# Half of a softmax's maximum subtractions moved from VectorE to ScalarE, in a four-stage attention pipeline with a new item order

## What was changed

Two of the four groups of heads on ScalarE.

For groups 1 and 3 (`B.d1`, `B.d3`) VectorE no longer subtracts. ScalarE writes `pw = mx - score`, in four activations of 128x128 per group, one for each head, with the head's maximum as the bias and -1.0 as the scale. The exponential of these groups takes its scale with the sign turned. VectorE's maximum now also waits until the same group of the tile before has been subtracted, since ScalarE reads `mx` on its own time. The item lists of all steps but step 0 are replaced by others that hold the same items; the list of the odd steps is shown as the example.

```diff
+def earlier_drained(eng, sems, st, name, j):
+    tile = earlier(st, j)
+    if tile is not None:
+        drained(eng, sems, tile[0], name, tile[1])
...
+                    if name in ("B.d1", "B.d3"):
+
+                        g = int(name[-1])
+                        bank, _ = st.ring(f"B.s{g}", j)
+                        act.wait_ge(b_max, b.tile(4, j, g + 1))
+                        for k in range(4):
+                            h = 4 * g + k
+                            last = nc.scalar.activation(pw[:, h, :], ring[:, bank, 128 * k:128 * k + 128], ACT.Identity,
+                                                        bias=mx[:, h:h + 1], scale=-1.0)
+                        last.then_inc(ring_drained[bank], 1)
...
                         nc.scalar.activation(pt[:, 4 * g:4 * g + 4, :].rearrange("r h t -> r (h t)"), r, ACT.Exp,
-                                             scale=float(HD0) ** -0.5).then_inc(ring_drained[bank], 1)
+                                             scale=(-1.0 if g % 2 else 1.0) * float(HD0) ** -0.5).then_inc(ring_drained[bank], 1)
...
                     if name in ("B.s0", "B.s1", "B.s2", "B.s3"):
                         g = int(name[-1])
                         dve.wait_ge(ring_filled[bank], fill)
+                        earlier_drained(dve, ring_drained, st, f"B.s{g}", j)
                         v.tensor_reduce(out=mx[:, 4 * g:4 * g + 4], in_=r.rearrange("t (h r) -> t h r", r=128),
                                         axis=AX.X, op=ALU.max).then_inc(b_max, 1)
-                    if name in ("B.d0", "B.d1", "B.d2", "B.d3"):
+                    if name in ("B.d0", "B.d2"):
...
     "odd": items("""
-        A.xT:0 B.s0:0 C.q0:0 B.d0:0 C.q1:0 A.qk:0 B.s1:0 A.rest:0 B.d1:0 B.lin0:0 B.lin1:0 B.lin2:0 A.vw:0
-        A.mid:0 B.s2:0 B.s3:0 B.d2:0 B.d3:0 C.q2:0 B.t0:0 A.lo:0 A.enc:0 C.q3:0 B.t1:0 B.t2:0 C.s0:0
...
+        L.load:0 A.xT:0 C.q0:0 B.lin0:0 B.s0:0 B.s1:0 B.d0:0 B.lin1:0 B.s2:0 C.q1:0 B.d1:0 B.d2:0 C.q2:0
+        A.qk:0 A.rest:0 A.enc:0 B.t0:0 K.vo:1 B.s3:0 B.s0:1 C.q3:0 A.emid:0 A.elo:0 C.s0:0 A.mid:0 A.lo:0
...
```

More of the change, by code:

```diff
@@ L102 @@
     1: items("""
-        A.xT:0 L.load:0 A.enc:0 A.qk:0 A.rest:0 A.w0:0 A.emid:0 A.mid:0 A.w1:0 A.elo:0 A.load:0 A.vw:0 A.lo:0
-        A.w2:0 A.rd:0 L.norm:0"""),
+        L.load:0 A.xT:0 A.qk:0 A.enc:0 A.emid:0 A.elo:0 A.rest:0 A.w0:0 A.vw:0 A.load:0 A.mid:0 A.lo:0 L.norm:0
+        A.w2:0 A.w1:0 A.rd:0"""),
     2: items("""
-        A.xT:0 A.qk:0 A.enc:0 P.v0:1 A.vw:0 A.emid:0 A.rest:0 A.elo:0 B.s0:0 B.s1:0 B.d0:0 P.v1:1 A.mid:0
-        B.d1:0 B.s2:0 B.t0:0 B.s3:0 B.t1:0 A.w0:0 B.d2:0 B.lin0:0 B.lin1:0 B.lin2:0 B.lin3:0 B.d3:0 A.load:0
@@ L108 @@
-        A.lo:0 B.s0:1 B.d0:1 A.w1:0 B.t2:0 B.s1:1 B.d1:1 B.t3:0 B.s2:1 B.s3:1 B.lpv:0 B.pv:0 A.w2:0
-        B.t0:1 B.d2:1 B.d3:1 B.o:0 B.norm:0 B.t1:1 B.t2:1 B.t3:1 P.k0:0 P.k1:0 B.cT:0 L.load:0 A.rd:0
-        B.pv:1 B.op:0 B.o:1 B.norm:1 B.xT:0 L.norm:1 P.v2:1 B.cT:1 P.v3:1 B.op:1 K.vo:1 K.kT:1 B.xT:1"""),
-    3: items("""
[L112 to L118, removed]
@@ L119 @@
-    "even": items("""
[L120 to L127, removed]
@@ L128 @@
-    "odd": items("""
-        A.xT:0 B.s0:0 C.q0:0 B.d0:0 C.q1:0 A.qk:0 B.s1:0 A.rest:0 B.d1:0 B.lin0:0 B.lin1:0 B.lin2:0 A.vw:0
-        A.mid:0 B.s2:0 B.s3:0 B.d2:0 B.d3:0 C.q2:0 B.t0:0 A.lo:0 A.enc:0 C.q3:0 B.t1:0 B.t2:0 C.s0:0
[L131 to L135, removed]
@@ L136 @@
-    16: items("""
[L137 to L143, removed]
@@ L144 @@
-    17: items("""
[L145 to L150, removed]
+        A.xT:0 A.qk:0 A.enc:0 P.v0:1 P.v1:1 P.v2:1 A.rest:0 B.s0:0 A.mid:0 B.s1:0 A.emid:0 B.d0:0 P.v3:1
@@ new lines @@
+        B.d1:0 B.s2:0 A.lo:0 A.vw:0 A.w1:0 B.t0:0 B.s3:0 A.elo:0 B.lin0:0 B.s0:1 B.d2:0 B.d3:0 A.w0:0
+        B.lin1:0 B.t1:0 B.t2:0 B.t3:0 B.d0:1 B.lin2:0 B.lin3:0 B.s1:1 B.d1:1 B.s2:1 B.s3:1 B.d2:1 B.d3:1
+        B.pv:0 B.lpv:0 B.t0:1 B.t1:1 P.k0:0 P.k1:0 A.w2:0 B.t2:1 B.t3:1 A.load:0 B.o:0 B.norm:0 L.norm:1
+        B.pv:1 L.load:0 B.cT:0 B.o:1 A.rd:0 B.norm:1 K.vo:1 K.kT:1 B.op:0 B.cT:1 B.xT:0 B.op:1 B.xT:1"""),
+    3: items("""
+        A.xT:0 B.s0:0 B.d0:0 C.q0:0 C.q1:0 B.s1:0 A.qk:0 A.rest:0 A.vw:0 B.lin0:0 A.enc:0 B.d1:0 B.s2:0
+        B.s3:0 C.q2:0 A.mid:0 B.d2:0 C.q3:0 B.d3:0 B.lin1:0 C.s0:0 A.emid:0 B.t0:0 B.s0:1 B.t1:0 A.w0:0
+        B.lin2:0 B.t2:0 C.d0:0 B.d0:1 A.lo:0 C.e0:0 A.elo:0 L.load:0 B.s1:1 B.t3:0 B.lin3:0 A.w1:0 B.s2:1
+        A.load:0 C.n0:0 B.d1:1 C.s1:0 C.d1:0 B.s3:1 B.pv:0 C.e1:0 C.n1:0 B.lpv:0 B.t0:1 B.d2:1 B.d3:1
+        C.p0:0 C.s0:1 B.o:0 B.norm:0 A.w2:0 C.p1:0 C.d0:1 C.e0:1 C.s1:1 B.t1:1 C.d1:1 B.t2:1 C.n0:1
+        K.vo:1 A.rd:0 C.e1:1 B.t3:1 C.n1:1 B.cT:0 C.y:0 L.norm:1 B.pv:1 C.p0:1 C.p1:1 B.op:0 B.o:1
+        C.fin:0 B.norm:1 C.y:1 B.cT:1 B.xT:0 B.op:1 K.kT:1 B.xT:1 C.fin:1"""),
@@ new lines @@
+    "even": items("""
+        A.xT:0 B.s0:0 B.d0:0 C.q0:0 B.s1:0 C.q1:0 A.qk:0 A.rest:0 B.t0:0 B.s2:0 B.d1:0 B.d2:0 A.enc:0
+        P.v0:1 C.q2:0 B.lin0:0 B.s3:0 B.s0:1 A.load:0 C.q3:0 C.s0:0 B.d3:0 A.emid:0 B.d0:1 A.elo:0 A.mid:0
+        A.w0:0 A.vw:0 B.t1:0 C.d0:0 C.e0:0 B.t2:0 B.t3:0 L.load:0 A.lo:0 B.s1:1 B.d1:1 C.n0:0 B.lin1:0
+        B.lin2:0 P.k0:0 B.s2:1 B.s3:1 B.lin3:0 B.pv:0 B.d2:1 C.s1:0 B.d3:1 B.t0:1 A.w1:0 C.d1:0 C.e1:0
+        P.v1:1 C.p0:0 C.n1:0 B.lpv:0 C.s0:1 C.d0:1 B.t1:1 B.t2:1 C.e0:1 B.t3:1 B.o:0 B.norm:0 C.p1:0
+        C.s1:1 C.d1:1 C.n0:1 B.cT:0 B.pv:1 C.e1:1 C.n1:1 B.op:0 B.o:1 B.norm:1 C.y:0 P.k1:0 B.cT:1
+        A.w2:0 C.p0:1 C.p1:1 B.xT:0 B.op:1 L.norm:1 A.rd:0 C.fin:0 P.v2:1 P.v3:1 K.vo:1 B.xT:1 C.y:1
+        K.kT:1 C.fin:1"""),
@@ new lines @@
+    "odd": items("""
+        L.load:0 A.xT:0 C.q0:0 B.lin0:0 B.s0:0 B.s1:0 B.d0:0 B.lin1:0 B.s2:0 C.q1:0 B.d1:0 B.d2:0 C.q2:0
+        A.qk:0 A.rest:0 A.enc:0 B.t0:0 K.vo:1 B.s3:0 B.s0:1 C.q3:0 A.emid:0 A.elo:0 C.s0:0 A.mid:0 A.lo:0
+        B.d3:0 B.d0:1 B.t1:0 C.d0:0 A.vw:0 A.w0:0 B.t2:0 B.t3:0 C.e0:0 B.s1:1 B.s2:1 B.lin2:0 B.lin3:0
+        C.n0:0 C.s1:0 C.d1:0 B.d1:1 B.pv:0 C.e1:0 A.load:0 B.lpv:0 B.d2:1 A.w1:0 C.n1:0 B.s3:1 C.p0:0
+        C.s0:1 B.o:0 B.d3:1 B.t0:1 C.d0:1 C.p1:0 C.e0:1 B.norm:0 C.s1:1 B.t1:1 B.t2:1 C.d1:1 C.e1:1
+        A.w2:0 C.n0:1 C.n1:1 B.t3:1 C.y:0 L.norm:1 B.pv:1 A.rd:0 B.cT:0 C.p0:1 C.p1:1 B.o:1 B.norm:1
+        C.fin:0 B.op:0 C.y:1 B.cT:1 K.kT:1 B.op:1 B.xT:0 B.xT:1 C.fin:1"""),
@@ new lines @@
+    16: items("""
+        A.xT:0 B.lin0:0 C.q0:0 B.s0:0 B.s1:0 C.q1:0 B.d0:0 B.s2:0 A.qk:0 A.enc:0 B.d1:0 B.d2:0 B.s3:0
+        A.rest:0 C.q2:0 P.v0:1 P.v1:1 B.d3:0 P.v2:1 C.q3:0 B.t0:0 B.lin1:0 B.lin2:0 B.lin3:0 A.emid:0 B.s0:1
+        A.mid:0 A.w1:0 B.t1:0 A.load:0 C.s0:0 B.d0:1 A.w0:0 C.d0:0 B.t2:0 B.s1:1 A.lo:0 B.t3:0 B.s2:1
+        A.elo:0 B.lpv:0 B.d1:1 C.e0:0 C.s1:0 B.s3:1 C.d1:0 P.v3:1 B.d2:1 C.n0:0 B.pv:0 P.k0:0 B.d3:1
+        C.e1:0 B.t0:1 A.w2:0 C.n1:0 B.t1:1 B.o:0 B.t2:1 B.t3:1 C.p0:0 C.s0:1 B.pv:1 C.d0:1 B.norm:0
+        K.vo:1 C.p1:0 C.s1:1 B.cT:0 B.o:1 C.e0:1 B.norm:1 C.d1:1 A.rd:0 C.n0:1 C.e1:1 C.n1:1 C.y:0
+        B.op:0 B.cT:1 P.k1:0 A.vw:0 C.p0:1 B.op:1 C.fin:0 C.p1:1 B.xT:0 B.xT:1 C.y:1 C.fin:1 K.kT:1"""),
@@ new lines @@
+    17: items("""
+        C.q0:0 C.q1:0 B.s0:0 B.s1:0 K.kT:1 B.s2:0 B.lin0:0 B.lin1:0 B.d0:0 B.d1:0 K.vo:1 B.d2:0 C.q2:0
+        C.q3:0 B.t0:0 B.lin2:0 B.s3:0 B.t1:0 C.s0:0 B.d3:0 B.lin3:0 B.t2:0 B.s0:1 C.d0:0 C.e0:0 B.s1:1
+        B.d0:1 B.s2:1 C.n0:0 B.t3:0 B.lpv:0 C.s1:0 C.d1:0 B.d1:1 B.pv:0 B.d2:1 C.e1:0 B.s3:1 B.d3:1
+        B.t0:1 C.n1:0 C.p0:0 C.s0:1 B.o:0 B.t1:1 B.t2:1 C.d0:1 B.norm:0 B.t3:1 C.p1:0 C.s1:1 B.cT:0
+        C.d1:1 C.e0:1 B.pv:1 B.o:1 C.e1:1 C.n0:1 C.n1:1 B.norm:1 B.op:0 C.y:0 B.cT:1 C.p0:1 C.p1:1
+        B.op:1 B.xT:0 B.xT:1 C.fin:0 C.y:1 C.fin:1"""),
@@ L151 @@
     18: items("""
-        C.q0:0 C.q1:0 C.q2:0 C.q3:0 C.s0:0 C.d0:0 C.s1:0 C.d1:0 C.e0:0 C.n0:0 C.e1:0 C.p0:0 C.n1:0
-        C.s0:1 C.d0:1 C.p1:0 C.s1:1 C.e0:1 C.d1:1 C.e1:1 C.n0:1 C.n1:1 C.y:0 C.fin:0 C.p0:1 C.p1:1
+        C.q0:0 C.q1:0 C.q2:0 C.q3:0 C.s0:0 C.d0:0 C.s1:0 C.d1:0 C.e0:0 C.n0:0 C.e1:0 C.n1:0 C.p0:0
+        C.s0:1 C.p1:0 C.d0:1 C.s1:1 C.e0:1 C.d1:1 C.e1:1 C.n0:1 C.n1:1 C.y:0 C.p0:1 C.p1:1 C.fin:0
         C.y:1 C.fin:1"""),
```

## The computation

```python
# layer 0, window part (linear part left out)
scores = jnp.einsum('bthd,bshd->bhts', q, k_win) * (1.0 / math.sqrt(hd))
allowed = (j <= i) & (j >= i - WINDOW)
scores = jnp.where(allowed, scores, jnp.finfo(scores.dtype).min)
probs = jax.nn.softmax(scores, axis=-1)
window_out = jnp.einsum('bhts,bshd->bthd', probs, v_win).reshape(B, T_dec, D_MODEL)
combined = jnp.concatenate([linear_out, window_out], axis=-1)
return residual + combined @ Wout
# layer 1
attn = jax.nn.softmax(scores1, axis=-1)
out = jnp.einsum('bhqk,bkhd->bqhd', attn, v).reshape(B, Sq, H * Dh) @ Wo
y = layernorm(x + out) * ln_gamma + ln_beta
```

## Baseline

| | before |
|---|---|
| time, median of 3 | 622.23 us |
| the profiled execution's own time | 622.62 us |
| its span in the trace | 620.8 us |
| busy: PE (TensorE) | 550.9 us (89%) |
| busy: DVE (VectorE) | 536.7 us (86%) |
| busy: ACT (ScalarE) | 373.4 us (60%) |
| busy: POOL (GpSimd) | 308.2 us (50%) |
| `B.d` subtractions on VectorE (L929) | 128 of 128x512 |

### One profiled run, no edit

How to read it: one execution, slowest core, us unless ns; L and a number is a source line. 1 busy time by engine, 2 the same in 40 slices (tenths; PEclk the granted TensorE clock), 3 DMA queues, 4 the chain that set the end, 5 groups by cost and what they waited for, 6 DMA issues and landing times.

```text
span 620.8 us, 16916 instructions
## 1 busy us (share of the span) xinstructions
PE 550.9 (89%) x6333; PEld 478.9 (77%) x6333; DVE 536.7 (86%) x1248; ACT 373.4 (60%) x761; POOL 308.2 (50%) x337
## 2 busy tenths in 40 slices
PE   2629899999999999999999999999999999999754
PEld 1617688788888888888878888888888887887653
DVE  2678798999899998989899998989899998979753
ACT  1306674758567665858576766757586756757421
POOL 2130454648363755557373646457473746365313
PEclk9659999999999999999999999999999999999958
DMA  6384958186825766295827664285828673660100
GB/s 213 100 91 96 129 101 112 50 118 152 103 73 73 118 117 96 75 108 136 113 62 101 132 104 73 74 105 139 107 62 114 142 94 78 94 89 2 27 17 10
DMA packets 149078, 58.98 MB, mean 95 GB/s; under 512 B 81286, under 2 KB 146566, under 8 KB 148998
## 3 DMA queue, kind: packets, MB, share of 16 engines
q1 hardware_dynamic: 148998, 57.90, 55.1%
HBM read 33.23 MB, written 16.25 MB: 80 GB/s over the span
## 4 chain that ended last, share of the span: by engine, by line
DVE 54%; PE 28%; issue 11%; POOL 4%; ACT 3%; DMA 0%; DVEq 0%; SPq 0%; POOLq 0%; ACTq 0%
DVE mx L922 9%; DVE pw L929 7%; PE ring L691 6%; DVE qT L960 5%; DVE mx L973 4%; PE ring L676 4%; DVE lsum L987 3%; DVE pex L980 3%; PE ring L614 3%; PE ring L683 3%; PE ring L623 2%; DVE lo L879 2%; POOL pex L1072 2%; DVE kb L841 2%; DVE zn L1007 1%
## 5 line engine op out<-in xcount | busy, mean ns | idle before, releaser
L1072 POOL TENSOR_TENSOR pex<-pex,rsum 128x512 f32<-128x512 f32 x64 | 66.0, 1042 | 149.8 <-DVE rsum L990 149.8
L800 ACT COPY qs<-ring 64x512 f32<-64x512 f32 x128 | 74.3, 580 | 24.2 <-PE ring L489 20.0
L1064 POOL TENSOR_TENSOR qs<-qs,sinT 128x512 f32<-128x512 f32 x60 | 76.8, 1280 | 20.5 <-ACT qs L800 20.5
L1067 POOL TENSOR_TENSOR qT<-qT,qs 128x512 f32<-128x512 f32 x60 | 78.2, 1303 | 13.0 <-DVE qT L960 6.0
L929 DVE TENSOR_TENSOR pw<-ring,mx 128x512 f32<-128x512 f32 x128 | 84.0, 675 | 0.5
L776 ACT ACTIVATE pt<-ring 128x512 f32<-128x512 f32 x128 | 71.5, 600 | 21.4 <-PE ring L614 20.1
L922 DVE TENSOR_REDUCE mx<-ring 128x4 f32<-128x512 f32 x128 | 83.9, 678 | 0.1
L614 PE MATMUL ring<-ident,pw 128*128 128x128 f32 x512 | 70.7, 275 | 2.4 <-DVE pw L929 2.4
L676 PEld LDWEIGHTS ring<-kbd,qT 128*128 128x128 f32 x512 | 69.8, 198 | 2.5
L676 PE MATMUL ring<-kbd,qT 128*128 128x128 f32 x512 | 69.8, 281 | 0.0
L691 PE MATMUL ring<-vo,pT 128*128 128x128 f32 x512 | 64.5, 280 | 2.5 <-ACT pT L809 2.0
(11 more groups left out here) (159 smaller groups left out, 1315.4 us busy)
## 6 DMA issues: line engine op xcount, KB each, us to landing
vo<-vpair SPq DMA_DIRECT2D x32, 256.0 KB, 3.9
qst<-stack SPq DMA_DIRECT2D x32, 192.0 KB, 6.0
kst<-stack SPq DMA_DIRECT2D x16, 384.0 KB, 9.0
qlin<-stack SPq DMA_DIRECT2D x32, 192.0 KB, 6.3
kst<-stack SPq DMA_DIRECT2D x16, 288.0 KB, 6.1
stack<-hi SPq DMA_DIRECT2D x16, 240.0 KB, 2.4
stack<-hi SPq DMA_DIRECT2D x16, 192.0 KB, 2.1
stack<-mid SPq DMA_DIRECT2D x16, 160.0 KB, 2.1
```

Source lines behind the costliest of these rows:

```text
L800: last = cp(qs[64 * e:64 * e + 64, n % 2, :], r[64 - 64 * e:128 - 64 * e, :])
L1064: g.tensor_tensor(out=part, in0=part, in1=sin, op=ALU.mult).then_inc(c_qp, 1)
L1067: g.tensor_tensor(out=qT[:, 2 * n:2 * n + 2, :], in0=qT[:, 2 * n:2 * n + 2, :], in1=part, op=ALU.add).then_inc(c_qr, 1)
L1072: g.tensor_tensor(out=pex[:, i, :].rearrange("t (h s) -> t h s", s=S), in0=pex[:, i, :].rearrange("t (h s) -> t h s", s=S), in1=rs, op=ALU ...
```

## Forecast, written ahead of the run

VectorE and TensorE together were taken to bound the kernel. Of 2.6 us a step taken off VectorE, 0.5 to 1.3 would return, 8 to 21 us over 16 steps, centre 13: 609 us, range 596 to 624.

## Timing with the edit

Run time went up by 3.0%.

The changed kernel takes 640.74 us, the median of 4 runs (639.41 to 642.97), against 622.44 us for the kernel before beside it: a ratio of 1.030, with a 95% interval of 1.0286 to 1.0314. It is slower by 18.3 us where 609 us was forecast. The profiled execution of the changed kernel is the slowest of its four; that of the kernel before is close to its median.

The account below looks back on a forecast made before the run.

Parts of the forecast that it names:

- The 42 us taken off VectorE, 2.6 us a step: VectorE: 64 of 128 subtractions at 0.66 us each leave it, 42 us over 16 steps, the ceiling of the gain.
- The 75 to 90 us of activations on ScalarE, 350 ns alone: ScalarE: 256 added activations of 128x128, about 350 ns alone, perhaps 300 overlapped; about 5 us a step.
- the 85% of the forecast: ScalarE after the change: about 85% busy, going from some 23.5 to 28.5 us a step of 34.5 us.
- The gain of 0.5 to 1.3 us a step, from banks handed back earlier: VectorE hands banks back earlier under the new order; 0.5 to 1.3 of 2.6 us return per step, 8 to 21 us overall.
- the 1 to 3 us of slack: TensorE: shows 95 to 99% busy, but its records include pipeline latency, so real slack was estimated at 1 to 3 us a step.
- The new order: Replaced item lists: expected to let VectorE hand banks back earlier; no cost was set against them.
- The strongest way to the other side: In-order ScalarE delivers exponentials, `qs` and `pT` late; TensorE waits 0.5 us or more at several items a step: 630 us.

## Review

### Why the prediction was wrong

**The outcome.** The kernel was forecast at 609 us (596 to 624) and takes 640.7 against 622.4 us. The main cause, 13 of the 18.3 us, is one VectorE instruction that the change doesn't name: `lo<-rest,mid`, the last part of a split of f32 values in three bf16 ones in the first layer. In the changed kernel it stands beside GpSimd's instruction `qT<-qT,qs` (part of the rotary embedding), where it takes 1.35 us in place of 0.68, ahead of a subtraction whose bank TensorE waits for. With the item moved by a few places in two lists, and all else as in the changed kernel, the kernel took 627.75 us. With the item in its place but written by an instruction that reads one SBUF tensor, it took 627.10 us, and `lo` 672 ns on average.

**The added 0.67 us of `lo` became 13 us by three steps.** First, it falls on VectorE once a step, in 13 of the 16. Second, TensorE waits longer: in odd steps 1.58 us for the bank of `B.s2:1` (scores of the third head group), and in even steps 1.1 us at `B.lpv` (a product of the linear attention), whose bank is freed by a VectorE subtraction further back in the same queue; with `lo` short these waits are 0.3 to 0.9 us and 0.5 to 0.6 us. Third, TensorE's clock falls after the long wait in three of the six odd steps that have the regular list. The windows of the changed kernel around the wait that ends at 371.18 us (the third figure from the end of a row is the granted clock):

```profile
367.00:372.00 5.00, 2.76 (x24) 2.05 (x24) 5.00 (x8) 3.61 (x10) 2.84 (x3) 0.96 0.41 115
371.00:372.00 1.00, 0.82 (x7) 0.63 (x8) 1.00 (x3) 0.24 (x1) 0.00 (x0) 0.82 0.32 100
372.00:373.00 1.00, 1.00 (x6) 0.74 (x4) 1.00 (x3) 1.00 (x3) 0.00 (x0) 0.50 0.16 47
373.00:374.00 1.00, 1.00 (x7) 1.00 (x6) 0.71 (x2) 1.00 (x4) 0.17 (x1) 0.50 0.09 16
374.00:375.00 1.00, 1.00 (x16) 0.78 (x19) 0.15 (x1) 0.59 (x3) 0.87 (x1) 0.50 0.87 137
375.00:376.00 1.00, 1.00 (x68) 0.94 (x64) 0.97 (x2) 0.00 (x0) 0.00 (x0) 0.97 0.51 76
```

In the five microseconds from 367 us TensorE was busy for only 2.76 us. Then it ran at 0.50, the 1.2 GHz level, for about 3.5 us, and that pair of steps took 72.2 us where pairs without a fall took 70.4 to 70.7: some 1.6 us each, three times. In both kernels with `lo` short there is no such fall between 80 and 560 us, and two steps take 69.0 to 69.2 us (one pair 69.9). How many of the six steps have a fall seems to vary: over the four executions of the changed kernel the mean granted clock is lowest (0.971) in the two slowest and highest (0.976) in the fastest, 639.41 us. For the move of `lo` the sum comes out: TensorE's waits between 100 and 560 us are 25.2 us in the changed kernel and 15.8 us with `lo` moved, so 9.4 us less, and three falls at 1.6 us are 4.8; the two profiled spans differ by 15.0 us (640.5 and 625.5).

**The 42 us taken off VectorE, 2.6 us a step.** The term was right in size for the subtractions (84.0 to 43.3 us) and wrong as a net sum: `lo` gave back 7.1 us and the scaling `sinkm`, which also came to stand beside GpSimd, 4.9 us (its neighbour `coskm` got 3.0 us shorter). VectorE's busy time fell by 19.5 us. Most of the rest of the difference is no added work: the busy times of all VectorE groups, each by itself, add up to 30.4 us less, and the instructions that are left overlap one another less than before.

**The 75 to 90 us of activations on ScalarE, 350 ns alone.** They took 73.5 us, 380 ns alone and 287 ns apart (73.5 / 256). The Trainium skill, "ScalarE: Activation LUTs", section "What ACT_TABLE_LOAD costs", gives about 280 ns plus 0.833 ns an element for an activation with a bias per partition, by which 387 ns is the estimate here, and an overlap of some 93 ns between neighbours; the trace agrees with both (380 ns, and 380 - 287 = 93). The busy time of ScalarE rose by 62.6 us, 3.9 us a step and not 5, to 21.9 of 30 us in mid run, 73% and not the 85% of the forecast.

**The gain of 0.5 to 1.3 us a step, from banks handed back earlier.** This step failed. Even with `lo` cured by its move, two steps take 69.1 us against 68.7 before (means of five pairs): VectorE was busy for 28 us less (508.6 against 536.7 us) and it bought nothing. TensorE was busy for 28.6 to 29.7 of 30 us before the change, and its waits for others between 100 and 560 us add up to only 16.7 us, 1.2 us in each of some 13.4 steps. That is the low end of the 1 to 3 us of slack that the prediction put on a step, and a gain of 1.3 us would have needed all of it. With `lo` moved the waits are 15.8 us: curing `lo` takes them back to where they were and no lower, as new ones have come in place of the old. The wait for GpSimd's `pex` fell from 4.9 to 0.6 us, but TensorE waits 4.1 us for the subtractions that ScalarE now does, and 3.7 us at `B.lpv`. That TensorE's own work is the floor fits both traces (its share of the chain goes from 28% to 49% in the kernel with `lo` moved, VectorE's from 54% to 30%), but no run took work from TensorE, so it is argued and not shown.

**The new order was given no cost.** This is the other step that failed, and the one that turned a missing gain into a loss. The prediction priced the arithmetic and let the new order only help; that an instruction which nobody edited could get longer by its new neighbours was a term of nothing, and it measured 0.67 us a step in `lo`, 13 us in the time. It is not the lists alone that do it. With the new lists and VectorE still doing all subtractions (667.8 us, 45 us over the kernel before) `lo` was long in the odd steps; with the ScalarE route under the old lists (652.5 us, 30 us over) it was long in all steps of the mid run. Lists and route together decide what meets what, so neither can be priced by itself.

**The strongest way to the other side was half of a truth.** It said that ScalarE, late and in order, would hold up TensorE, for 630 us. Under the old lists ScalarE's lateness does cost: VectorE waits 35.3 us for ScalarE's copies `qs` (2.1 us before the change), and one activation per group in place of four gives 14.6 us back (637.9 us). Under the new lists, the ones that were measured, TensorE waits 0.67 us for ScalarE's subtraction in each odd step. One activation in place of four takes this wait away, but the time stays (641.4 us), as TensorE's next wait, the one behind `lo`, grows from 1.58 to 2.4 us.

**What stays open.** With `lo` cured by moving it, the kernel is 5.7 us over the one before. In its trace the last norm starts 0.9 us later than before (514.5 against 513.6 us), and from there to the end it takes 111.0 us against 107.2, so most of the rest lies in the last steps, 16 to 18, with their own lists, in which one stage after the other falls away (step 16 has no load and norm any more). TensorE's clock is at the lower level from about 564.2 to 567.7 us there, a fall that the kernel before doesn't have. In the trace with `lo` in its place but short, the slowest of its six executions, the rest lies elsewhere: the last norm starts 4.6 us later than before and 108.9 us are left. No run took these apart, and none shortened ScalarE's subtraction with `lo` short, so its 4.1 us of waits may have a part in the 5.7 us.

### What to carry to other kernels

When instructions change places, ask what GpSimd does at the time of each VectorE instruction that reads two SBUF tiles or scales one SBUF tile into another: an instruction that nobody edited can double in length and be the one that the bottleneck waits for. Compare the mean length of every group of instructions between the two traces first: here 1216 against 773 ns for `lo` pointed at the cause. And where two engines are both over 90% busy, count how long the other one waits before a gain is summed: here TensorE had 1.2 us of waits a step, and the 2.6 us taken off VectorE could not buy more.

### What the runs showed of the hardware that was not expected

- A VectorE subtraction with both sources in SBUF (128x512) took 0.68 us alone and 1.35 us when it started inside a GpSimd instruction that reads SBUF; a VectorE reduction of the same size with one SBUF source took 0.67 us at the same place, with a spread of 669 to 686 ns over all 16. The Trainium skill, "SBUF — State Buffer", section "Who interferes with whom", says that a VectorE instruction with two SBUF inputs contends with a GpSimd instruction that reads SBUF and that a reduction never does on this chip, and the section "SBUF: two separate sides" that whoever starts first keeps the shared pair of ports for the whole instruction. The runs agree: `lo` started 0.45 us into the GpSimd instruction (227.91 against 227.46 us) and ended 0.53 us behind its end, and wherever it started, 0.39 to 1.07 us into a GpSimd instruction that went on for another 0.2 us or more, in the kernel before, the changed one and the five experiments that keep its form, it ended about 0.55 us behind that one's end. The reduction was not touched.
- A single scaling between SBUF tiles, `sinkm` (128x128), took 0.28 us apart from GpSimd and 1.09 us beside it, nearly four times as long: it started 0.03 us into a GpSimd instruction and ended 0.08 us behind its end. By the section "Who interferes with whom" of the same page of the Trainium skill this form can claim the shared ports too.
- After a wait of 0.67 us and, two microseconds on, one of 1.58 us, TensorE went to 1.2 GHz for about 3.5 us in three steps out of six, and not in the other three with the same waits: it was busy for 2.76 us of the five from 367 us, with a fall behind them, and for 2.75 us of the five from 225 us, with none. With the second wait at 0.30 or 0.9 us it never happened in mid run; with one wait of 2.8 us, in the kernel with the new lists and all subtractions on VectorE, it happened in all six. The waits alone don't decide it: under the old lists with one activation a group the clock fell at about 227.5 us, where TensorE had been busy for 3.33 of the five microseconds before.
